# Cross attention with both heads on row halves, four query chunks, and maxima filled two at a time

**Profile.** How to read it: one execution, slowest core, us unless ns; L and a number is a source line. 1 busy time by engine, 2 the same in 40 slices (tenths; PEclk the granted TensorE clock), 3 DMA queues, 4 the chain that set the end, 5 groups by cost and what they waited for, 6 DMA issues and landing times. The chain is left out here.

```text
span 1476.7 us, 24352 instructions
## 1 busy us (share of the span) xinstructions
PE 1194.5 (81%) x9298; PEld 586.1 (40%) x9298; DVE 1020.6 (69%) x2051; ACT 717.4 (49%) x1463; POOL 525.7 (36%) x273
## 2 busy tenths in 40 slices
PE   5768898899899769789999989999998993384544
PEld 3422233333223456344444444444444431272223
DVE  6779988788875275677575757566765512976978
ACT  3136776777787521124444444444444452325762
POOL 8000000000000030046667676756676894510004
PEclk8879999999999966799999999999999996597967
DMA  3700003020000230520404040402213003500001
GB/s 104 185 22 1 2 2 48 2 47 2 1 2 1 105 140 24 152 49 14 122 14 122 14 123 14 109 27 78 58 58 65 14 23 104 203 30 1 1 0 57
DMA packets 36378, 78.86 MB, mean 53 GB/s; under 512 B 6241, under 2 KB 16514, under 8 KB 35878
## 3 DMA queue, kind: packets, MB, share of 16 engines
q1 hardware_dynamic: 36070, 77.03, 18.9%
q0 software_dynamic: 192, 0.27, 0.2%
HBM read 49.09 MB, written 28.18 MB: 52 GB/s over the span
## 5 line engine op out<-in xcount | busy, mean ns | idle before, releaser
L1130 POOL TENSOR_TENSOR total<-total,xprobs 128x1410 f32<-128x1410 f32 (+12 forms) x160 | 397.4, 2484 | 235.6 <-ACT xprobs L1178 231.1
L1178 ACT ACTIVATE xprobs<-psum 128x193 f32<-128x193 f32 (+5 forms) x560 | 222.9, 428 | 336.8 <-PE psum L1332 187.1
L532 DVE TENSOR_REDUCE mx<-psum 128x2 f32<-128x1024 f32 (+3 forms) x320 | 327.9, 1062 | 66.3 <-PE psum L583 37.0
L513 ACT ACTIVATE probs<-psum 128x512 f32<-128x512 f32 (+3 forms) x640 | 295.8, 538 | 144.8 <-PE psum L629 85.8
L1218 DVE CUSTOM_DVE_ANT_0 xjunk<-psum,contraction_rows 128x512 f16<-128x512 f32 (+3 forms) x448 | 239.4, 584 | 85.5 <-PE psum L1282 48.4
L624 PE MATMUL psum<-contraction_rows 64*128 64x512 f16 (+3 forms) x640 | 174.3, 353 | 24.5 <-ACT probs L513 13.9
L1309 PE MATMUL psum<-xprobs,v_st 128*64 128x193 f32 (+5 forms) x1120 | 181.8, 440 | 7.6 <-ACT xprobs L1178 7.2
L575 PE MATMUL psum<-contraction_rows 64*128 64x512 f16 (+3 forms) x640 | 145.8, 361 | 29.1 <-DVE mx L532 26.1
L1327 PE MATMUL psum<-QHH,KHL 128*128 128x193 f16 (+5 forms) x560 | 165.6, 302 | 2.9 <-ACT xprobs L1178 2.4
L1277 PE MATMUL psum<-KHL,QHH 128*128 128x512 f16 (+3 forms) x448 | 147.7, 350 | 24.8 <-DMA KM<-xdense_qk 14.9
L1328 PE MATMUL psum<-contraction_rows,KM 128*128 128x193 f16 (+5 forms) x560 | 164.5, 298 | 0.0
(11 more groups left out here) (184 smaller groups left out, 1705.2 us busy)
## 6 DMA issues: line engine op xcount, KB each, us to landing
xdense_qk<-xdense SPq DMA_DIRECT2D x32, 400.2 KB, 4.0
QHH<-xdense_qk SPq DMA_DIRECT2D x16, 400.2 KB, 7.2
KHL<-xdense_qk SPq DMA_DIRECT2D x16, 400.2 KB, 7.1
contraction_rows<-dense_qk SPq DMA_DIRECT2D x48, 128.0 KB
at<-att_x SPq DMA_DIRECT2D x3, 2048.0 KB, 8.5
att_x<-att SPq DMA_DIRECT2D x8, 448.0 KB, 2.5
contraction_rows<-xdense_qk SPq DMA_DIRECT2D x8, 400.2 KB, 10.2
KM<-xdense_qk SPq DMA_DIRECT2D x8, 400.2 KB, 11.3
```

The source lines that it names most:

```text
L513: nc.scalar.activation(probs[:, i % SETS, j, q0:], s_ps(n)[:, q0:], ACT.Exp, scale=1.0 / SELF_ONE).then_inc(exp_done, 1)
L532: nc.vector.tensor_reduce(mx[c][:, j:j + 2, t, i], pair(n)[:, :, 0:keys], AX, ALU.max).then_inc(aux_used, 1)
L1130: nc.gpsimd.tensor_tensor(total[0:rows, c, :, q0:n], total[0:rows, c, :, q0:n], probs[0:rows, i % SETS, :, q0:n], ALU.add).then_inc(sum_do ...
L1178: nc.scalar.activation(probs[0:rows, i % SETS, h, lo:hi], s_ps(n)[0:rows, 0:hi - lo], ACT.Exp, scale=1.0 / XONE).then_inc(exp_done, 1)
```

**Timings so far.**

- time, median of 3 (lowest to highest): 1483.79 us (1482.48 to 1485.68)
- the profiled execution's own time: 1478.92 us
- its span: 1476.7 us
- TensorE matmul busy: 1194.5 us (81%)
- VectorE busy: 1020.6 us (69%)
- ScalarE busy: 717.4 us (49%)
- GpSimd busy: 525.7 us (36%)
- mean granted TensorE clock: 0.914

**Computes.**

```python
q = (x @ Wq) * scale                       # 16 heads of 64
k, v = split(cond @ Wkv)
dots = where(mask, q @ k.T, -big)          # per head
dots = where(causal, dots, -big)
x = layernorm(x + softmax(dots) @ v @ Wo + bo)
```

**Change tried.** Head pairs stay; each head now contracts on its own 64 rows of TensorE, with the two heads' matmuls issued in turn on the upper and lower row half. A score tile of both heads is four products a head (high·high, high·low, low·high, and a row pair of mask and maxima in `KR`, `QR`) in place of two. A maximum is the high·high product alone, of both heads at once, and takes two of the three item banks. Projections stay in SBUF (`QK`, three turns deep): the trip through DRAM is gone. Queries go in four chunks of 512, 384, 384 and 321, each within one bank; scores have four banks, the weighed output one, `probs` six buffers in place of three. Items are moved to after every second key tile, as is `weigh`, for two key tiles at a time. The turned maxima of a chunk come one maximum later than their place, and the plan of the first two turns is new.

```diff
-XC0 = 7
+XCT = (0, 4, 7, 10, 13)
+XNC = 4
...
     out = []
-    for t in range(XC0 * c, XC0 if c == 0 else XKT):
-        for h in range(2):
-            for i, (k0, keys) in enumerate(pieces(min(P * t + P, SX))):
-                out.append(("max", p, c, t, h, k0, keys, i))
+    for t in range(XCT[c], XCT[c + 1]):
+        for i, (k0, keys) in enumerate(pieces(min(P * t + P, SX))):
+            out.append(("max", p, c, t, k0, keys, i))
...
-XQS = [(0, P * XC0), (P * XC0, SX - P * XC0)]
-XKTS = [XC0, XKT]
-XNT = [XC0, XKT - XC0]
+XQS = [(P * XCT[c], min(P * XCT[c + 1], SX) - P * XCT[c]) for c in range(XNC)]
+XKTS = XCT[1:]
+XNT = [XCT[c + 1] - XCT[c] for c in range(XNC)]
...
-        for c in range(2):
+        for c in range(XNC):
             n = XQS[c][1]
             for kt in range(XKTS[c]):
                 q0 = max(0, P * kt - XQS[c][0])
-                segments = [(lo, hi) for lo, hi in ((q0, BANK), (max(q0, BANK), n)) if lo < hi]
-                tiles += [((p, c, kt, h, lo, hi), hi - lo + OVERHEAD) for h in range(2) for lo, hi in segments]
+                tiles.append(((p, c, kt, q0, n), 2 * (n - q0 + OVERHEAD)))
...
+    spread(project(0, 0), -0.30, -0.29)
+    spread(maxima(0, 0), -0.20, -0.10)
+    spread(project(0, 1) + [("v", 0, 0)], -0.09, -0.07)
+    spread(maxima(0, 1), -0.06, -0.02)
+    spread(project(0, 2), 0.00, 0.02)
+    spread([("v", 0, 1)], 0.03, 0.04)
+    spread(maxima(0, 2), 0.05, 0.20)
+    spread(project(0, 3), 0.10, 0.14)
+    spread([("v", 0, 2), ("v", 0, 3)], 0.16, 0.22)
+    spread(maxima(0, 3), 0.23, 0.46)
+    for n in range(np_):
+        spread(project(1, n), 0.30 + 0.07 * n, 0.37 + 0.07 * n)
+    spread([("v", 1, n) for n in range(nv)], 0.60, 0.90)
+    for c, (a, b) in enumerate(((0.47, 0.55), (0.60, 0.72), (0.72, 0.88), (0.88, 1.06))):
+        spread(maxima(1, c), a, b)
+    for p in range(2, XP):
+        a, b = (0.60, 1.05) if p == 2 else (p - 2 + 0.06, p - 2 + 0.95)
+        spread([it for n in range(np_) for it in project(p, n)], a, b)
...
+        for c, (a, b) in enumerate(((-0.92, -0.80), (-0.80, -0.60), (-0.60, -0.35), (-0.35, -0.03))):
+            spread(maxima(p, c), p + a, p + b)
...
-        start = p - 2 if p != 1 else -1.6
-        spread([(k, p, n) for k in "qk" for n in range(np_)], start + 0.03, start + 0.9 if p > 1 else start + 0.3)
...
-        spread(cross_items(p, 0) + [("shift", p, 0)], *((p - 0.82, p - 0.57) if p != 1 else SECOND[0]))
-        spread(cross_items(p, 1) + [("shift", p, 1)], *((p - 0.52, p - 0.04) if p > 1 else SECOND[1] if p else FIRST_LATE))
...
-            spread(sums, end + 0.09, end + 0.18)
-    return tiles, interleave(tiles, items)
+        for c in range(XNC):
+            items.append((turn * (p + end[c] + 0.06), ("sum", p, c)))
+    order = [it for _, it in sorted(items, key=lambda x: x[0])]
+    when = {it: at for at, it in items}
+    for p in range(XP):
+        for c in range(XNC):
+            here = order.index(("shift", p, c))
+            following = next((it for it in order[here:] if it[0] == "max"), None)
+            if following and (p or c):
+                when["shift", p, c] = when[following] + 1e-3
+    head, after, tail, _ = interleave(tiles, [(at, it) for it, at in when.items()])
...
+    for (key, _), (following, _) in zip(tiles, tiles[1:]):
+        if key[2] % 2 == 0 and following[2] == key[2] + 1:
+            after[following] = after[key] + after[following]
+            after[key] = []
+
+    banks, at = {}, 0
+    for group in (head, *(after[key] for key, _ in tiles), tail):
+        for _, it in group:
+            banks[it] = at
+            at += 2 if it[0] == "max" else 1
+    placed = lambda group: [(banks[it], it) for _, it in group]
+    return tiles, (placed(head), {key: placed(x) for key, x in after.items()}, placed(tail), banks)
...
-    SRING, RING, SETS = 3, 3, 3
+    SRING, RING, SETS = 4, 3, 6
...
         s_ps = lambda n: m.psum[:, n % SRING, :]
-        o_ps = m.psum[:, 3:5, :].rearrange("p a b -> p (a b)")
+        o_ps = m.psum[:, 4, :]
         aux = lambda n: m.psum[:, 5 + n % RING, :]
...
-                def projections_out(p):
-                    sp.wait_ge(aux_used, number["k", p, np_ - 1] + 1)
...
-                def lay_out(p):
-
-                    sp.wait_ge(dense_out, 64 * (p + 1))
...
-                    for tile, half, part in ((m.QHH, 0, 0), (m.KHL, 0, 2), (m.KHL, 1, 3), (m.QHH, 1, 0),
-                                             (m.QL, 0, 1), (m.KM, 0, 2)):
-                        sp.dma_start(tile[XD * half:XD * half + XD, p % 2, :, 0:SX],
-                                     d.xdense[p % 2, part].rearrange("(h d) q -> d h q", h=2)).then_inc(rows_in, 16)
...
-                        _, _, c, t, h, k0, keys, i = it
+                        _, _, c, t, k0, keys, i = it
                         rows = key_rows(t)
...
+                            if h:
+                                dve.wait_ge(aux_ready, n + 2)
+                            nc.vector.tensor_tensor_reduce(
+                                out=junk[0:rows, (n + h) % RING, 0:keys], in0=aux(n + h)[0:rows, 0:keys],
...
-                    if n >= RING:
-                        pe.wait_ge(aux_used, n - RING + 1)
+                    QK = m.QK[:, p % 3]
+                    last_bank = n + 1 if it[0] == "max" else n
+                    if last_bank >= RING:
...
                     elif it[0] == "max":
-                        _, _, c, t, h, k0, keys, i = it
-                        if (c, t, h, i) == (0, 0, 0, 0):
-                            pe.wait_ge(rows_in, 96 * (p + 1))
+                        _, _, c, t, k0, keys, i = it
+                        if (t, i) == (XCT[c], 0):
+                            pe.wait_ge(aux_used, number["k", p, (sum(XQS[c]) - 1) // BANK] + 1)
                         rows = key_rows(t)
-                        last = nc.tensor.matmul(bank[0:rows, 0:keys], m.QHH[:, side, h, P * t:P * t + rows],
-                                                m.KHL[:, side, h, k0:k0 + keys], start=True, stop=True)
-                        if k0 + keys == min(P * t + P, SX):
-
+                        diagonal = k0 + keys == min(P * t + P, SX)
+                        for h in range(2):
+                            half = slice(XD * h, XD * h + XD)
+                            last = nc.tensor.matmul(aux(n + h)[0:rows, 0:keys], QK[half, 0, P * t:P * t + rows],
+                                                    QK[half, 2, k0:k0 + keys], start=True, stop=True)
+                            if not diagonal:
+                                last.then_inc(aux_ready, 1)
+                        if diagonal:
                             at = P * t - k0
-                            last = nc.tensor.matmul(bank[0:rows, at:at + rows], m.big_ident[:, 0:rows], m.tri_qk[:, 0:rows],
-                                                    start=False, stop=True, skip_group_check=True)
+                            for j, cut in enumerate((0, HALF)):
+                                for h in range(2):
+                                    half = slice(XD * h, XD * h + XD)
+                                    last = nc.tensor.matmul(aux(n + h)[0:rows, at + cut:at + rows], big_half[half, j, 0:rows],
+                                                            half_qk[half, j, cut:rows], start=False, stop=True,
+                                                            skip_group_check=True)
+                                    if j:
+                                        last.then_inc(aux_ready, 1)
+                        return
...
-                for n, (key, _) in enumerate(tiles):
-                    p, c, kt, h, lo, hi = key
-                    par, qa, rows = p % 2, XQS[c][0], key_rows(kt)
+                for number_of_pair, (key, _) in enumerate(pairs):
+                    p, c, kt, lo, hi = key
+                    n, QK = 2 * number_of_pair, m.QK[:, p % 3]
+                    qa, rows = XQS[c][0], key_rows(kt)
                     q0 = max(0, P * kt - qa)
                     keys, cols = slice(P * kt, P * kt + rows), slice(qa + lo, qa + hi)
-                    out = s_ps(n)[0:rows, 0:hi - lo]
+                    diagonal = P * kt >= qa and lo == q0
                     if kt == 0:
-                        pe.wait_ge(shift_in, 16 * (2 * p + c + 1))
-                    if n >= SRING:
-                        pe.wait_ge(exp_done, n - SRING + 1)
-                    nc.tensor.matmul(out, m.KHL[:, par, h, keys], m.QHH[:, par, h, cols], start=True, stop=True)
-                    last = nc.tensor.matmul(out, m.KM[:, par, h, keys], m.QL[:, par, h, cols], start=False, stop=True,
-                                            skip_group_check=True)
-                    if P * kt >= qa and lo == q0:
-
-                        last = nc.tensor.matmul(out[:, 0:rows], m.big_ident[:, 0:rows], m.tri_kq[:, 0:rows],
-                                                start=False, stop=True, skip_group_check=True)
```

(156 more changed lines are left out.)

90 lines of the change are left out of this document (36 added, 54 removed).

**Predicted.** The prediction took TensorE to bound the cross attention, with GpSimd leaned on only in the last turn. Its terms, 40 + 15 + 12 - 20, gave 47 us faster, 1437 us, range 1380 to 1505.

**Outcome.**

| | before | after |
|---|---|---|
| time, median (lowest to highest) | 1483.85 us (1482.48 to 1489.53) | 1543.32 us (1541.18 to 1546.35) |
| the profiled execution's time, its span | 1478.92, 1476.7 us | 1542.59, 1540.7 us |
| cross attention's first score exponential | 624.5 us | 598.7 us |
| feed-forward's first transfer behind it | 1242.6 us | 1306.0 us |

A forecast was written before the change was run, and what follows sets the result against it.

The forecast's parts named there:

- TensorE bounds the stage: Cross attention before the change: TensorE matmuls busy 57 of 60 us at full clock, VectorE 43.5, GpSimd 40.
- Maxima on two row halves save some 40 us: Cross attention maxima: 448 matmuls, busy 147.7 us, become 224 pairs, each counted as one; some 40 us of 74 taken.
- The trip through DRAM, 15 us, goes: Cross attention: the 14.9 us in which maxima waited for the layout through DRAM go away, counted as 15 us.
- The start gains 12 us: Start of the cross attention: projections kept in SBUF and a shorter head were estimated to gain 12 us.
- The bursts cost 20 us, as VectorE has room: Items after two key tiles: TensorE waits for VectorE reductions of 0.58 us; VectorE about 73% busy; 20 us set against the gain.
- The way to the other side: Bursts after two key tiles: uncovered TensorE waits make the kernel 55 us slower, at 1539 us; chance of slower 0.24.
- the 67 us of gain: Cross attention: the predicted savings of 40 us on maxima, 15 on the DRAM trip and 12 at the start.

**Why the prediction was wrong.**

The kernel was forecast 47 us faster (1437 us, 1380 to 1505) and came out 59 us slower, at 1543 us. The main cause: holding the items (maxima, projections, sums) back to every second key tile gathers them into bursts, and TensorE, in order, waits in each for VectorE to free one of three banks. Its waits for VectorE in the turns rose from 21 to 115 us; those of a maximum for the reduction of an earlier one alone rose from 0.4 to 78 us.

- **TensorE bounds the stage**: right for the kernel before. In the changed one no engine is full; the bound is the alternation of TensorE and VectorE through three banks.
- **Maxima on two row halves save some 40 us**: they did become cheap, busy 80.9 us in place of 147.7, but no such time shows in the result, nor with the items spread over up to 68 places a turn: that run gained 28 us ahead of the first score exponential, and its turns, with more of the first projections in them, took 633 us for 618. Only TensorE's share of an item shrank; the reduction behind it stayed at 0.58 us, and in a burst that sets the pace. The Trainium skill says in "TensorEngine Tiling (Array Packing)", section "PSUM Bottleneck", that tiling speeds up TensorE and not the emptying of PSUM, which after a fourfold speed-up may become the bottleneck. The trace agrees for two row halves: reductions busy 242.8 us for 239.4 while the matmuls fell by 67 us; the emptying bounds the bursts alone, as VectorE is busy 35 of 60 us.
- **The trip through DRAM, 15 us, goes**: right, that wait is gone (13.1 us in the turns before, none after).
- **The start gains 12 us**: the first exponential came 26 us sooner. Part of that is work moved into the turns, so what it is worth by itself stays open.
- **The bursts cost 20 us, as VectorE has room**: this is the step that failed. That VectorE was busy only 73% of a window says nothing of the pace within a burst: TensorE waited 1.25 and 0.79 us behind reductions, and then VectorE was idle for 4.5 us while TensorE worked through scores. The waits for VectorE grew by 94 us, not 20.
- **The way to the other side, 0.85 us of wait in each of 144 groups, 122 us against 67 gained, 1539 us**: this was the mechanism, and it had been given too small a chance. That its 1539 us lies so near 1543 is in part luck: maxima waited 0.90 us on average, but 87 times rather than 144, and the 67 us of gain show in no run.

The runs bear this out from both sides. With the reductions cut to 64 keys and all else kept, the changed kernel took 1474 us. With items after every key tile, 34 places a turn in place of 18, it took 1507 us, so undoing the grouping of items alone gave back 36 of the 59 us lost; with weighing ungrouped too, and one bank awaited at a time, 1496 us; with the items also split before and behind the weighing, 1469 us, faster than before by 0.8% (interval 0.6% to 0.9%). And the kernel before, with its items held back to every second key tile and nothing else (11 places a turn in place of 70), took 1610 us, 129 us more. That a maximum takes two of three banks at once is a side matter: to wait for them one by one gave 12 us.

Not settled: how much of the loss the clock carries, which fell with the waits (next but one section), and what each other part of the change is worth. With the items spread out and the weighing ungrouped the rest came to 12 us against the kernel before, not the 67 that the prediction counted for it, with 33 us of waits for VectorE still there.

**What to carry to other kernels.**

When work for a second engine is filled in between the tiles of an in-order engine, count the places as well as the work: here 18 places a turn in place of 70, with three banks between the engines, cost more than halved matmuls gave back. Compare the largest burst's time on the slower engine with the banks that it may run ahead in; an average busy share does not show it. A fast way to test such a suspicion is to shorten only the consumer's instruction, and to give the old kernel the new order alone. And read the start of one matmul against the next as well as the rows of waits: a matmul that stands alone counts as busy to its modelled end, and hides a part of the wait.

**What the runs showed of the hardware.**

In one burst the clock fell behind the waits. In these windows of the changed kernel (busy us of TensorE, its weight loads, VectorE, ScalarE, GpSimd; then the granted clock) TensorE is busy 0.75 and 1.21 of 2 us, and the next 4 us run at 0.54 and 0.61 of full speed, most of them at the lower of its two levels, 1.2 GHz in place of 2.4:

```profile
938.00:940.00 2.00, 2.00 (x18) 0.79 (x16) 1.83 (x4) 0.87 (x2) 1.38 (x2) 1.00 0.01 4
940.00:942.00 2.00, 0.75 (x11) 0.19 (x5) 1.83 (x6) 0.87 (x2) 1.61 (x2) 1.00 0.27 98
942.00:944.00 2.00, 1.21 (x16) 0.61 (x16) 1.55 (x6) 0.00 (x0) 1.31 (x1) 1.00 0.00 1
944.00:946.00 2.00, 2.00 (x10) 0.77 (x8) 1.04 (x4) 0.87 (x2) 0.54 (x1) 0.54 0.05 9
946.00:948.00 2.00, 2.00 (x12) 0.38 (x8) 0.00 (x0) 0.00 (x0) 1.26 (x1) 0.61 0.00 0
948.00:950.00 2.00, 1.86 (x28) 1.44 (x26) 0.43 (x1) 0.87 (x2) 0.78 (x1) 1.00 0.00 0
```

The weighing of one key tile pair there took 2.83 us; the next one, at full clock, 1.51 us:

```profile
944.26 2.83 PE L1327 MATMUL psum<-xprobs,v_st 128*64 128x384 f32 x8
...
952.62 1.51 PE L1327 MATMUL psum<-xprobs,v_st 128*64 128x384 f32 x8
```

Not every wait does this: 10 us before, TensorE was busy 0.76 of 2 us behind one wait of 1.24 us, and the windows behind it stayed at 1.00. Over the turns the granted clock is 0.94 in the changed kernel, 0.98 before and 0.97 in the run with up to 68 places a turn. Were TensorE streaming throughout, 0.06 of 710 us against 0.02 of 620 us would be 43 us against 12, so at most some 30 us of the loss; this is an estimate from the windows, and no run held the clock by itself.

A reduction also shrank by less than its width: over 64 keys it took 221 ns on average, over 512 keys 687 ns, so an eighth of the columns still cost a third of the time.
